# Feed-forward of batch 0 and third norm of batches 0 and 1 moved from the second block into the last iterations of the first

### What does this kernel compute?

```python
def first_layer(x, enc):                       # x: 8 x 256 x 512, 16 heads
    q, k, v = split(layernorm1(x) @ w_qkv + b_qkv)
    x = x + attention(q, k, v, ltor_mask) @ w_ao + b_ao
    q = layernorm2(x) @ w_q + b_q
    k, v = split(enc @ w_kv + b_kv)
    x = x + attention(q, k, v, cross_mask) @ w_co + b_co
    return x + gelu(layernorm3(x) @ w1 + b1) @ w2 + b2      # w1: 512 x 2048, w2: 2048 x 512

def second_layer(x, state):                    # 32 heads of 16
    xa = ln(x); sx = shifted(xa) - xa
    r, w, k, v, g = (project(xa + sx * mix) for mix in five_mixes)
    for t in range(256):                       # per head, 16 x 16 state
        out = r_t @ (u * k_t v_t + s); s = k_t v_t + w_t * s
    x1 = x + (group_norm(out) * silu(g)) @ Wo.T
    return x1 + sigmoid(xr2 @ Wfr.T) * (relu(xk2 @ Wfk.T) ** 2 @ Wfv.T)
```

### What was edited?

Feed-forward of batch 0 and the third norm of batches 0 and 1 are done in the attention block's last three iterations, as streams named t7, t8 and t9 (in the iterations of b = 7, 8 and 9). Their tiles take turns in the attention block's PSUM banks, in places of streams that have run out. The tensors that pass from one block to the other are allocated once around both: the two weight buffers and the GELU output lie in the place of w_qkv, the inputs and outputs in those of x_new, enc and hT1. The recurrent block begins with its third round (l of batch 2, f of batch 1, n of batch 0). Its vectors, its bias rows and its head constants are loaded and built in the attention block, and the waits for its other first weights stand at their first uses. The score tensor is halved to one group of four heads. Both hardware loops are written out as straight code.

```diff
@@ -16,11 +16,23 @@
...
+FF_ORDER = [(1, 0), (1, 1), (2, 0), (1, 2), (2, 1), (1, 3), (2, 2), (2, 3)]
...
@@ -100,14 +111,23 @@
...
-        G_TILES = [XQ, CO, CO, XK, XQ, XK, HT1, HT1, XV, XV, Q, AO, AO, K, ENCT, ENCT, Q, K, HT2, HT2, V, V]
-        BANK = [n % len(G) for n in range(len(G_TILES) - 1)] + [1]
-        SHIFT = {"out": -2, "cross": -1, "self": 0, "next": 1}
+        F1_7, F2_7, HT3_7 = ("t7", "f1", "act"), ("t7", "f2", "dve"), ("t7", "hT3", "act")
+        F1_8, F2_8, HT3_8 = ("t8", "f1", "act"), ("t8", "f2", "dve"), ("t8", "hT3", "act")
+        F2_9 = ("t9", "f2z", "dve")
+        ORDER = [(XQ, F2_9), (CO,), (CO,), (XK, F2_9), (XQ,), (XK,), (HT1, HT3_7), (HT1, HT3_7), (XV,), (XV,),
+                 (Q, F1_7, F1_8), (AO, F1_8), (AO, F2_8), (K, F1_7, F2_8), (ENCT,), (ENCT,), (Q, F1_7, F1_8),
+                 (K, F1_7, F1_8), (HT2, HT3_8), (HT2, HT3_8), (V, F2_7, F2_8), (V, F2_7, F2_8)]
+        G_TILES = [tile for turn in ORDER for tile in turn]
+        BANK = [(n if n < len(ORDER) - 1 else 1) % len(G) for n, turn in enumerate(ORDER) for _ in turn]
+        SHIFT = {"out": -2, "cross": -1, "self": 0, "next": 1, "t7": 1 - BATCH, "t8": -BATCH, "t9": -BATCH - 1}
+        FF_STEPS = FF_ORDER
...
@@ -212,17 +245,19 @@
...
+        N_VECTOR_B_DMAS = len(T["vecs_b"]) + 3
+        vi_b = {name: i for i, name in enumerate(T["vecs_b"])}
 
         def run_iterations(eng, iteration):
 
             iteration(Turn(0, ("self", "next"), ("next",)))
             iteration(Turn(1, ("cross", "self", "next"), ("self", "next")))
             everything = ("out", "cross", "self", "next")
-            with eng.Fori(0, BATCH - 3) as f:
-                iteration(Turn(f + 2, everything, everything))
-            iteration(Turn(BATCH - 1, ("out", "cross", "self"), everything))
-            iteration(Turn(BATCH, ("out", "cross"), ("out", "cross", "self")))
-            iteration(Turn(BATCH + 1, ("out",), ("out", "cross")))
+            for b in range(2, BATCH - 1):
+                iteration(Turn(b, everything, everything))
+            iteration(Turn(BATCH - 1, ("out", "cross", "self", "t7"), everything))
+            iteration(Turn(BATCH, ("out", "cross", "t8"), ("out", "cross", "self", "t7")))
+            iteration(Turn(BATCH + 1, ("out", "t9"), ("out", "cross", "t8")))
 
         @block.sync
...
@@ -242,6 +295,16 @@
...
+                if "t7" in streams:
+                    sp.wait_ge(h_made["next"].sem, h_made["next"].at(b, 1))
+                    alone(sp)
+                    sp.wait_ge(xb_made.sem, xb_made.at(b, 1))
+                    alone(sp)
+                    sp.wait_ge(x_out.sem, x_out.at(0, 1))
+                    alone(sp)
+                    load_x2(0)
+                if "t8" in streams:
+                    next_ff(2, "f2", 1)
...
@@ -258,6 +334,20 @@
...
+                if "t7" in streams:
+                    next_ff(0, "f1", 1)
+                    next_ff(1, "f1", 3)
+                if "t8" in streams:
+                    next_ff(3, "f1", 5)
+                    next_ff(4, "f2", 3)
+                    next_ff(5, "f1", 7)
+                    next_ff(6, "f2", 5)
+                if "t9" in streams:
+                    next_ff(7, "f2z", 1)
+                    sp.wait_ge(*g_emptied(0, "f2z", 1))
+                    alone(sp)
+                    sp.dma_start(x3_dram[0, :, :].rearrange("(a p) n -> p a n", p=P),
+                                 xf[:, :].rearrange("p (a n) -> p a n", a=TT)).then_inc(x3_out.sem, 16)
 
             x_out.prime(sp)
             load_x(0)
@@ -273,8 +363,20 @@
...
+            sp.dma_start(keep["state_rows"][:, :], T["enc"][:, 0:2, :]).then_inc(vectors_b_in, 16)
             run_iterations(sp, iteration)
...
@@ -317,9 +419,35 @@
...
+                    if s == 7 and "t7" in streams:
+                        pool.wait_ge(*g_filled(b, "encT", 1))
+                        pool.wait_ge(x2_in.sem, x2_in.at(0, 1))
+                        pool.wait_ge(vectors_b_in, 16 * N_VECTOR_B_DMAS)
+                        alone(pool)
+                        nc.gpsimd.tensor_tensor(xf[:, :].rearrange("p (a n) -> p a n", a=TT),
+                                                x_new[:, :].rearrange("p (a n) -> p a n", a=TT),
+                                                keep["b2_all"][:, :, :].to_broadcast([P, TT, DM]), ALU.add)\
+                            .then_inc(xf_made.sem, 1)
...
@@ -420,6 +548,38 @@
...
+
+                def hidden_ff(self, d):
+
+                    pe.wait_ge(h_made["tail"].sem, h_made["tail"].at(d, 1))
+                    for k in range(2):
+                        self.turn("hT3", 2 * d + k, h)
+
+                def ff_weights(self, layer, quarter):
+                    n = FF_STEPS.index((layer, quarter))
+                    pe.wait_ge(ring_in[n % 2].sem, ring_in[n % 2].at(0, n // 2 + 1))
+                    return w_ring[n % 2]
+
+                def ff1(self, i):
+                    w1 = self.ff_weights(1, i // 2)
+                    bank, full = self.claim("f1", i, ("hT3", 1, 0) if i == 0 else None)
+                    for m in range(2):
+                        col = (2 * (i % 2) + m) * P
+                        for cg in range(CG):
+                            last = nc.tensor.matmul(bank[:, m * SEQ:(m + 1) * SEQ], w1[:, cg, col:col + P], hT1[:, cg, :],
+                                                    start=(cg == 0), stop=(cg == CG - 1))
+                    last.then_inc(full, 1)
+
+                def ff2(self, i):
+                    quarter, a = i // 2, i % 2
+                    w2 = self.ff_weights(2, quarter)
+                    earlier = (0, 1, 0, 1)[quarter]
+                    name, k = ("f2", i) if quarter < FQ - 1 else ("f2z", a)
+                    bank, full = self.claim(name, k, ("f1", 2 * quarter + 1, earlier) if a == 0 else None)
+                    for cg in range(CG):
+                        last = nc.tensor.matmul(bank[:, :], f1T(quarter, cg)[:, a * P:(a + 1) * P], w2[:, cg, :],
+                                                start=(cg == 0), stop=(cg == CG - 1))
+                    last.then_inc(full, 1)
 
             def scores(quad, masked=None):
 
@@ -485,9 +645,13 @@
                     if t.quad(s):
                         contexts(t.quad(s), t.quad_before(s))
 
+                t7, t8, t9 = (st in t.streams for st in ("t7", "t8", "t9"))
+
                 begin(0)
                 if cross:
...
@@ -522,19 +690,31 @@
                 begin(4)
                 if more:
                     fill.self_q(0)
+                if t7:
+                    fill.ff1(0)
+                if t8:
+                    fill.ff1(4)
                 turn(4)
                 if self_ and not cross:
                     pe.wait_ge(weights_in, 16 * N_WEIGHT_DMAS)
                 if self_:
                     fill.self_out(b, 0)
+                if t8:
+                    fill.ff1(5)
                 end(4)
 
                 begin(5)
                 if self_:
                     fill.self_out(b, 1)
+                if t8:
+                    fill.ff2(2)
                 turn(5)
                 if more:
                     fill.self_k(0)
+                if t7:
+                    fill.ff1(1)
+                if t8:
+                    fill.ff2(3)
                 end(5)
 
                 begin(6)
@@ -542,19 +722,37 @@
...
+                if t7:
+                    fill.ff1(2)
+                if t8:
+                    fill.ff1(6)
                 turn(6)
                 if more:
                     fill.self_k(1)
+                if t7:
+                    fill.ff1(3)
+                if t8:
+                    fill.ff1(7)
                 end(6)
 
                 begin(7)
                 if self_:
                     fill.hidden_cross(b)
+                if t8:
+                    fill.hidden_ff(1)
                 if more:
                     fill.self_v(0)
+                if t7:
+                    fill.ff2(0)
+                if t8:
+                    fill.ff2(4)
                 turn(7)
                 if more:
                     fill.self_v(1)
+                if t7:
+                    fill.ff2(1)
+                if t8:
+                    fill.ff2(5)
                 end(7)
...
@@ -656,6 +853,19 @@
...
+            def take_ff2(i):
+
+                if i == 0:
+                    dve.wait_ge(xf_made.sem, xf_made.at(0, 1))
+                name, k = ("f2", i) if i < 6 else ("f2z", i - 6)
+                if i >= 2:
+                    before = ("f2", i - 2)
+                    dve.wait_ge(*g_emptied(0, *before))
+                dve.wait_ge(*g_filled(0, name, k))
+                y = xf[:, i % 2 * DM:(i % 2 + 1) * DM]
+                nc.vector.tensor_tensor(y, g_bank(name, k)[:, :], y, ALU.add)\
+                    .then_inc(g_taken[G_TILES[place[name][k]][0], "dve"].sem, 1)
 
             def fill_mask(at):
...
@@ -733,19 +960,33 @@
...
```

(157 more changed lines are left out.)

184 lines of the change are left out of this document (97 added, 87 removed).

### What does the profiler show before the change?

One profiled execution on the slowest core, in us unless ns is written; L12 is line 12 of the kernel. 1 busy time (PEld: TensorE's weight loads), 2 busy tenths in 40 slices (PEclk: granted clock), 3 DMA queues, 4 the chain that ended last, 5 costly groups with the idle time before them and its releaser, 6 DMA issues.

```text
span 2242.8 us, 30164 instructions
## 1 busy us (share of the span) xinstructions
PE 1972.2 (88%) x11012; PEld 1352.9 (60%) x11012; DVE 1434.6 (64%) x2431; ACT 859.1 (38%) x2016; POOL 523.8 (23%) x248
## 2 busy tenths in 40 slices
PE   5789999999999854999998999999999998796455
PEld 4566676666665533667675766776767666564233
DVE  2366776666766430121388887787786878999951
ACT  2466676666665431222121422432423313231221
POOL 1233334334333230011020310302204103040100
PEclk9789999999999976999998999999999998888688
DMA  5000010000000005543545636447445454353321
GB/s 193 24 1 25 11 33 23 9 23 19 23 14 11 15 26 137 165 163 132 198 141 179 197 104 221 156 134 252 141 139 190 141 170 141 102 173 111 124 75 47
DMA packets 155185, 234.54 MB, mean 105 GB/s; under 512 B 24152, under 2 KB 72024, under 8 KB 155080
## 3 DMA queue, kind: packets, MB, share of 16 engines
q1 hardware_dynamic: 138184, 216.28, 29.3%
q10 hardware_dynamic: 16896, 16.80, 2.1%
HBM read 191.09 MB, written 41.96 MB: 104 GB/s over the span
## 4 chain that ended last, share of the span: by engine, by line
PE 44%; DVE 7%; ACT 3%; DMA 3%; issue 2%; SPq 2%; POOL 1%; POOLq 0%; ACTq 0%; DVEq 0%
PE b_f_bank L1511 10%; PE b_f_bank L1501 9%; PE b_a_bank L1534 8%; PE b_c_bank L1544 6%; PE b_a_bank L1553 4%; DVE b_ring L1739 3%; PE b_c_bank L1534 2%; PE b_y_bank L1573 2%; DVE b_ring L1728 1%; DMA b_o<-b_o_all 1%; PE b_c_bank L1553 1%; PE b_f_bank L1655 1%; DVE b_ring L1746 1%; POOL b_mixed L1417 1%; SPq L1348 0%
## 5 line engine op out<-in xcount | busy, mean ns | idle before, releaser
L299 POOL TENSOR_TENSOR a_prob<-a_prob,a_rowinv 128x1024 f32<-128x1024 f32 x128 | 242.4, 1894 | 511.0 <-DVE a_rowinv L657 510.9
L1739 DVE TENSOR_TENSOR_SCAN b_ring<-b_ws,b_ring 128x1028 f32<-128x1028 f32 x128 | 352.2, 2792 | 6.0 <-ACT b_ring L1951 3.1
L823 ACT ACTIVATE a_prob<-a_score,a_low 128x256 f32<-128x256 f32 x512 | 253.6, 497 | 246.7 <-DVE a_low L649 246.7
L1417 POOL TENSOR_TENSOR b_mixed<-b_mixed,b_xaT 128x1024 f32<-128x1024 f32 x40 | 120.0, 3000 | 620.9 <-DVE b_mixed L1756 620.9
L1511 PE MATMUL b_f_bank<-b_w_ring,b_f1T 128*128 128x512 f32 x512 | 240.2, 619 | 12.0 <-DMA b_w_ring<-in_w_dram 6.6
L1501 PE MATMUL b_f_bank<-b_hTf,b_w_ring 128*128 128x256 f32 x1024 | 236.4, 387 | 12.8 <-ACT b_xaT L1931 5.4
L1501 PEld LDWEIGHTS b_f_bank<-b_hTf,b_w_ring 128*128 128x128 f32 x1024 | 195.3, 193 | 48.9 <-issue 19.9
L649 DVE CUSTOM_DVE_ANT_0 a_score<-a_score,a_fill 128x256 f32<-128x256 f32 x512 | 196.6, 448 | 5.0 <-DVE a_score L636 0.2
L1788 DVE TENSOR_TENSOR b_xf<-b_f_bank,b_xf 128x512 f32<-128x512 f32 x64 | 44.0, 688 | 223.1 <-PE b_f_bank L1511 223.1
L636 DVE SCALAR_TENSOR_TENSOR a_score<-a_S,a_mask 128x1024 f32<-128x1024 f32 x128 | 150.8, 1220 | 51.9 <-PE a_S L435 51.9
L1511 PEld LDWEIGHTS b_f_bank<-b_w_ring,b_f1T 128*128 128x128 f32 x512 | 99.2, 198 | 130.8 <-issue 120.0
(11 more groups left out here) (155 smaller groups left out, 2960.9 us busy)
## 6 DMA issues: line engine op xcount, KB each, us to landing
b_w_ring<-in_w_dram SPq DMA_DIRECT2D x64, 1024.0 KB, 5.4
b_vs<-b_v_all SPq DMA_DIRECT2D x32, 512.0 KB, 6.2
b_shared<-in_Wv_dram SPq DMA_DIRECT2D x8, 1024.0 KB, 6.1
b_shared<-in_Wk_dram SPq DMA_DIRECT2D x8, 1024.0 KB, 5.6
b_shared<-in_Wg_dram SPq DMA_DIRECT2D x8, 1024.0 KB, 7.6
b_shared<-in_Wo_dram SPq DMA_DIRECT2D x8, 1024.0 KB, 8.8
b_shared<-in_Wfv_dram SPq DMA_DIRECT2D x8, 1024.0 KB, 6.7
b_shared<-in_Wfk_dram SPq DMA_DIRECT2D x8, 1024.0 KB, 5.9
```

The source lines that it names most:

```text
L299: nc.gpsimd.tensor_tensor(two, two, inv.to_broadcast([P, 2 * TT, SEQ]), ALU.mult)\
L823: last = nc.scalar.activation(prob[:, slot, a * SEQ:(a + 1) * SEQ], score[:, slot, a * SEQ:(a + 1) * SEQ], ACT.Exp, bias=low[:, head, a:a ...
L1417: nc.gpsimd.tensor_tensor(mixed[:, f % 2, :, :], mixed[:, f % 2, :, :], xaT[:, :, 1:SEQ + 1], ALU.add)\
L1739: last = nc.vector.tensor_tensor_scan(x_, flat(ws[:, :, :]), x_, 0.0, ALU.mult, ALU.add)
```

### How long did it take before?

| what | value |
|---|---|
| time, median of 3 runs | 2239.98 us (2239.05 to 2240.32) |
| the profiled execution's own time | 2244.5 us |
| its span | 2242.8 us |
| mean granted TensorE clock | 0.933 of full speed |
| busy in the span: PE (TensorE matmul) | 1972.2 us (88%) |
| PEld (TensorE weight load, beside PE) | 1352.9 us (60%) |
| DVE (VectorE) | 1434.6 us (64%) |
| ACT (ScalarE) | 859.1 us (38%) |
| POOL (GpSimd) | 523.8 us (23%) |

### What happened to the run time?

Change in run time: -3.2%.

The changed kernel takes 2170.05 us (median of four, 2155.11 to 2172.44) against 2239.52 us beside it: ratio 0.9677, 95% interval 0.9640 to 0.9714, so 69.5 us less. The execution profiled here is its fastest one (2155.11 us); the others took 2167.5 to 2172.4 us, and the first experiment shows where those 14 us lie.

A forecast was written before the change was run, and what follows sets the result against it. It took the stretch between the blocks to lie on the path to the end and the attention tail to be bound by the softmax chain; -101 + 34 + 8 = -59 us from 2240 gave 2181 us, between 2155 and 2210.

The forecast's parts named there:

- the stretch between the blocks: Attention block's last matmul to the recurrent block's third round: 36 us of waiting and 65 us of feed-forward vanish, -101 us.
- a longer tail of the attention block: Attention block's last iterations, 7 to 9: about 61 us of moved work, partly absorbed by idle time, lengthen them by 34 us.
- the opening that is left: Start of the recurrent block: shrinks from 36 to about 8 us, for last store, join and the state's transposes.
- The first term: Between the attention block's last matmul and the recurrent block's third round: the change removes both stretches, -101 us.
- straight code: Both hardware loops written out: should neither give nor take much, as TensorE is busy 61.49 of 63 us outside a loop.
- 26 of 61 us of moved TensorE work going into idle time: Attention block's tail: TensorE's idle time there should take some 26 us of the moved matmuls and transposes, about 61 us.
- GELU's table loads between the exponentials: ScalarE in the attention tail: two table changes per group at 1.28 us each, falling partly into the softmax chain.
- 12 + 14 + 8 us: Growth of the attention block's tail, estimated for iterations 7, 8 and 9 in turn, 34 us in all.
- The halved score tensor: Attention scores: halving costs nothing, since VectorE already waits for all exponentials of a group before writing the next scores.
- the earlier loads of vectors and constants: Attention block's start: loading more vectors there falls under its softmax latency, with no time added to the sum.

The follow-up runs named there:

- the first experiment: The changed kernel run again with no edit, beside the kernel before on the same chip: 2164.30 us, ratio 0.9649; its profiled execution took 2169.6 us.

### Why was the prediction right, and which of its terms were mis-sized?

The main cause of the gain is the move: batch 0's feed-forward, which had TensorE to itself for 65 us between the two blocks, now runs in the attention block's last iterations, whose softmax chain on the other engines left TensorE idle for 32.6 of their last 133 us. With the move alone undone the kernel took 2210.8 us against 2164.3 us with it, and 2242.0 us before: 46.5 of 77.7 us. The prediction (2181 us, faster) had the sign, the mechanism and a range that holds the measured 2170 us. Its sum was -101 us for the stretch between the blocks, +34 us for a longer tail of the attention block and +8 us for the opening that is left, -59 us. The first term was right; the tail was 13 us too long, the opening and the round behind it 5.5 us too short, and 11.5 us of straight code were not in it. These corrections give -78 us, close to the 77.7 us measured; but they mix single executions with medians, and with the loop's edges as the trace of the kernel before has them (8.1 instead of 11.5 us) they give -75 us, so the closeness is in part luck. That 2181 us came within 11 us of the result is luck in part too: the errors had different signs.

- The 101 us between the attention block's last matmul and the recurrent block's third round were said to go. They did: 102 us stood there before, 9.9 us are left. Right.
- The tail was to grow by 34 us, 26 of 61 us of moved TensorE work going into idle time. It grew by 20.9 us. The idle time was sized right (25.5 us); the error was to count the block's own matmuls as they ran. They had stood at a granted clock of 0.75 from 786 to 834 us; with TensorE filled the clock there is 0.96, and their busy time falls by 13 to 14.6 us (the 144 transposes of the probabilities from 328 to 273 ns each). With the moved matmuls cut to a quarter the clock fell back to 0.79. This is the largest mis-sized term.
- GELU's table loads between the exponentials were said to fall partly into the chain. They hardly do: with identity in place of GELU, which takes eight of the tail's loads away, the kernel took 0.9661 of the time of the kernel before, against 0.9649 with GELU, and the tail was some 2 us shorter.
- The prediction split the tail's growth by iterations, 12 + 14 + 8 us. The traces split it otherwise: 8.8 us come before the last exponential of the softmax chain and 12.1 us behind it. Cutting 44 us of the moved matmuls shortened the tail by some 11 us, 9.5 of them behind the chain. The growth of the chain stayed at 7.1 us with a quarter of the matmuls. No run separates what makes it: the third norm, the sums on VectorE and the GELU instructions themselves are still in it.
- The opening was to take 8 us and takes 9.9. Two pieces make it up. That TensorE no longer waits for all first weights is worth 12.4 us: with that wait alone put back the kernel took 2176.7 us. The join of the blocks became longer, 8.3 against 4.1 us without the move, as the attention block now waits for the moved work's last store to land (6.1 us, against 2.4 us for its last store without the move).
- The recurrent block's first round was taken as unchanged. It takes 3.6 us longer than before: 64 matmuls at its start took 16.1 instead of 14.05 us, as the granted clock was half for the first 4.1 us behind the gap, and 1.2 us are a wait for the third piece of weights.
- Straight code was said to give nothing, on the ground that code outside a loop kept TensorE just as busy. That compared the insides of rounds and not the edges between them. With both loops put back the kernel took 2175.8 us, 11.5 us more. At the two edges of the recurrent loop TensorE stood idle for 3.4 and 2.6 us and then worked at half clock, which cost 5.9 and 5.6 us (5.3 and 2.8 us in the profiled execution of the kernel before); in the attention loop the edges cost nothing, the two executions staying level within 0.1 us.

Taken together as if they added up, the move (46.5), the late waits (12.4) and the straight code (11.5 us) make 70.4 of 77.7 us. The last 7 us were not tested alone; the earlier loads of vectors and constants are what is left to hold them. That the parts add up is not shown: without the move the gap before the first feed-forward matmul fell from 40.2 to 14.3 us by early loads and late waits together, more than these two have in this sum. The halved score tensor and the shared tensors were not tried alone either; up to the tail the kernel before and the changed one run level, so the halved tensor costs nothing there.

### What carries over to other kernels?

Work that has an engine to itself between two phases belongs in the tail of the phase before, if that tail waits on a chain of other engines; price it by idle time, and then ask at what granted clock the tail's own matmuls run, since filling it may raise the clock and pay a part. Where a loop's body keeps an engine full, look at the edge as well: the row to read is idle time "issue" at the body's first line. Put the waits for weights at their first use, and look at what the join of two blocks itself has to wait for.

### What was not expected of the hardware?

- The chain-bound tail lost clock and not only time: from 786 to 834 us the granted clock was 0.75 where TensorE was busy 29.06 of 48 us, 0.79 at 33.18 and 0.96 at 43.63 us. Busy time alone does not order it: with the move undone it was 0.61 at 32.22 us.
- A loop's edge costs on TensorE depending on the loop: 3.4 and 2.6 us of idle issue time at the two edges of the recurrent loop, with a half clock behind them, nothing seen at those of the attention loop. The Trainium skill (Runtime: NRT & Kernel Launch, section Instruction fetch mechanics) says that a taken branch breaks the sequential prefetch of instructions and may force a fetch before execution goes on. The recurrent loop's edges agree with that, though no row shows the fetch; why the attention loop's do not show it stays open.
- Two executions of one and the same kernel differed by 14.5 us on one core. Of that 3.7 us were a stretch of low clock in the second attention iteration (0.86 against 0.97 from 110 to 160 us, with equal busy time), so a difference of that size between two single traces cannot yet be put down to a change.
